# Scores in two bank pairs of their own, rotations a step on, statistics ahead of sums, whitening bias on GpSimd, indexed writes spread

## The diff under test

S has the bank pairs 0 and 4 to itself; PT, Q and K share the pair 6, and T moves from bank 3 to bank 2. T, Q and K and the statistics ahead of them are placed a step earlier, and the rotations (now Q_turn and K_turn) are steps of their own, one step behind their matmuls. In ORDER the statistics stand ahead of sum, J stands behind O and S, and Q and K stand behind PT. The tile On has a second buffer in the spare tile. In the whitening, beta and the mean's share are broadcast over 128 partitions by the last small matmul, GpSimd adds this bias to X, and the K=1 bias matmuls are gone. The indexed writes of the second unit of layer 1 go from one step to eight (two writes in each), those of the last unit of layer 0 to every second step.

```diff
--- before.py
+++ after.py
@@ -103,8 +103,8 @@
 
 
 PIECES = BLOCKS * BT
-BLOCK_STEP = {"a_stats": -7, "a_y": -6, "T": -5, "Q": -4, "K": -3, "Q0": -3, "Kb0": -2, "Q1": -1, "Kb1": -1,
-              "V0": 0, "Vm0": 1, "V1": 2, "Vm1": 3, "J": 7, "J_add": 7, "stats1": 7, "rows": 8, "turn": 9}
+BLOCK_STEP = {"a_stats": -8, "a_y": -7, "T": -6, "Q": -5, "Q_turn": -4, "K": -4, "K_turn": -3, "Q0": -3, "Kb0": -2,
+              "Q1": -1, "Kb1": -1, "V0": 0, "Vm0": 1, "V1": 2, "Vm1": 3, "J": 7, "J_add": 7, "stats1": 7, "rows": 8, "turn": 9}
 UNIT_STEP = {"logits": 10, "route": 11, "gates": 11, "place": 12, "list": 13}
 PIECE_STEP = {"S": -1, "max": 0, "sub": 0, "exp": 0, "sum": 1, "norm": 1, "PT": 2, "O": 3}
 PUT_STEP = 12
@@ -119,13 +119,13 @@
 
 HEAD1 = {0: 0, 1: 1, 2: 2, 3: 3, 4: 8, 5: 10, 6: 16, 7: 18}
 ROUTE1 = (3, 5, 16, 24)
-PUT1 = {0: tuple([4] * 8), 1: tuple([6] * 8), 2: tuple(19 + j for j in range(8)), 3: tuple(27 + 2 * j for j in range(8))}
+PUT1 = {0: tuple([4] * 8), 1: tuple(8 + j for j in range(8)), 2: tuple(19 + j for j in range(8)), 3: tuple(27 + 2 * j for j in range(8))}
 TILE1 = 8
 
-ORDER = ("up", "Vm0", "Vm1", "J", "O", "S", "V0", "V1", "dn", "out", "xt", "ht", "T",
-         "a_y", "Kb0", "Kb1", "rows", "route", "white", "max", "J_add", "sub", "sum", "Q", "K", "exp", "Q0", "Q1", "norm",
-         "a_stats", "yc", "sum0", "stats1", "turn", "logits", "gates", "place", "list", "put",
-         "PT", "split", "fold_w", "fold", "c_stats", "yturn", "mean", "cov")
+ORDER = ("up", "Vm0", "Vm1", "O", "S", "J", "V0", "V1", "dn", "out", "xt", "ht",
+         "a_y", "Kb0", "Kb1", "rows", "route", "white", "max", "sub", "J_add", "stats1", "a_stats", "Q_turn", "K_turn", "sum", "exp",
+         "Q0", "Q1", "norm", "yc", "sum0", "T", "turn", "logits", "gates", "place", "list", "put",
+         "PT", "Q", "K", "split", "fold_w", "fold", "c_stats", "yturn", "mean", "cov")
 
 
 def tile_steps(layer, at):
@@ -153,7 +153,7 @@
         for name, s in UNIT_STEP.items():
             yield last + s, name, 2 * u + 1 if name == "logits" else u
         for j in range(UNIT):
-            yield last + PUT_STEP + j, "put", u * UNIT + j
+            yield last + PUT_STEP + (2 * j if u == 3 else j), "put", u * UNIT + j
     for e in range(E):
         yield SPLIT_STEP[e], "split", e
         yield FOLD_AT + FOLD_GAP * e - 2, "fold_w", e
@@ -197,11 +197,10 @@
 LAYER0, MIDDLE, LAYER1 = in_order(first_layer()), in_order(between()), in_order(second_layer())
 
 
-PAIR_BANKS, COV_BANKS = (0, 4, 6), (4, 5, 6, 7)
-UP_BANKS, WHITE_BANKS = (0, 7), (6, 4)
-BANK = {"T": 3, "V0": 3, "V1": 3, "turn": 3, "O": 2, "J": 3, "logits": 2, "place": 2, "xt": 1, "ht": 5, "dn": 4, "fold": 6}
-TURNS = {"S": PAIR_BANKS, "PT": PAIR_BANKS, "Q": PAIR_BANKS, "K": PAIR_BANKS, "up": UP_BANKS, "white": WHITE_BANKS,
-         "yturn": COV_BANKS, "mean": COV_BANKS, "cov": COV_BANKS}
+PAIRED = {"S": (0, 4), "PT": (6,), "Q": (6,), "K": (6,)}
+COV_BANKS, UP_BANKS, WHITE_BANKS = (4, 5, 6, 7), (0, 7), (6, 4)
+BANK = {"T": 2, "V0": 3, "V1": 3, "turn": 3, "O": 2, "J": 3, "logits": 2, "place": 2, "xt": 1, "ht": 5, "dn": 4, "fold": 6}
+TURNS = {**PAIRED, "up": UP_BANKS, "white": WHITE_BANKS, "yturn": COV_BANKS, "mean": COV_BANKS, "cov": COV_BANKS}
 SIDE, NEWTON0, NEWTON1 = 3, 6, 7
 
 
@@ -220,7 +219,7 @@
         needs[name, i] = [(b, filled[b])] if filled[b] else []
         table[name, i] = (b, filled[b])
         filled[b] += 1
-        if TURNS.get(name) is PAIR_BANKS:
+        if name in PAIRED:
             pair_end[b + 1] = filled[b]
             if single_end[b + 1]:
                 needs[name, i].append((b + 1, single_end[b + 1]))
@@ -334,11 +333,15 @@
         mean_c, cov, covd, sig, N1, tmpn = (matrices[:, k, :] for k in range(6))
         Pm = matrices[:, 6:8, :]
         N2, whiten = covd, cov
-        brow = sb("brow", [1, P])
+        brow = sb("brow", [P, P])
 
         def features(i):
 
             return Wh[0][:, i, :].bitcast(F32)
+
+        def on(n):
+
+            return On if n % 2 else spare[:, 0:BLOCK]
 
         def sx(p):
 
@@ -389,7 +392,7 @@
         y_out = [sem(f"y_out{k}") for k in range(FLIGHTS)]
         xh_sb, sg_sb = sem("xh_sb"), sem("sg_sb")
         fetched_in = [sem(f"fetched_in{k}") for k in range(4)]
-        x_sum, stored = sem("x_sum"), sem("stored")
+        x_sum, x_beta, stored = sem("x_sum"), sem("x_beta"), sem("stored")
 
 
         TRACE_STEP, FIRST_STEP = 10, 13
@@ -567,7 +570,7 @@
                 if i > 0:
                     wait_full(pool, "S", BT * i - 3 + 2 * h)
                 pool.tensor_tensor(Q[:, at], tq[:, 0, at], tq[:, 1, at], ALU.add).then_inc(q_m, 1)
-            if name == "K":
+            if name == "K_turn":
                 wait_freed(pool, "K", i)
                 pool.tensor_tensor(kr, tk[:, 0, :], tk[:, 1, :], ALU.add).then_inc(k_r, 1)
             if name == "norm":
@@ -577,6 +580,11 @@
                     .then_inc(p_nrm, 1)
             if name == "stats1":
                 pool_power("m", i)
+            if name == "white":
+                if i == 0:
+                    pool.wait_ge(brow_sb, 1)
+                pool.wait_ge(y_sb["c"], BT * (i + 1))
+                pool.tensor_tensor(xb(i), xb(i), over_tiles(brow[:, :]), ALU.add).then_inc(x_beta, 1)
             if name == "c_stats":
                 pool_power("c", i)
             if name == "route":
@@ -696,7 +704,7 @@
                                bank[:, b:b + 2, :].rearrange("p b n -> p (b n)"), ACT.Copy).then_inc(free("PT", i), 1)
             if name == "O":
                 k, b = i % BT, wait_full(act, "O", i)
-                act.activation(On[:, k * P:(k + 1) * P], bank[:, b, 0:P], ACT.Copy).then_inc(free("O", i), 1)
+                act.activation(on(i // BT)[:, k * P:(k + 1) * P], bank[:, b, 0:P], ACT.Copy).then_inc(free("O", i), 1)
 
             if name == "rows":
                 u, rows = i // 2, unit_rows(i // 2)
@@ -839,10 +847,10 @@
                     dve.wait_ge(ld_small, 16)
                     dve.wait_ge(abias_ps, 1)
                     v.tensor_tensor(att_bias[:, :], bank[:, SIDE, 0:P], par("proj_bias"), ALU.add).then_inc(abias_sb, 1)
-            if name == "Q":
+            if name == "Q_turn":
                 after(dve, q_m, 2 * i)
                 rotate("Q", i, tq, 0, q_t)
-            if name == "K":
+            if name == "K_turn":
                 after(dve, k_bd, 8 * i)
                 rotate("K", i, tk, 2, k_t)
             if name == "max":
@@ -871,6 +879,7 @@
                 v.tensor_tensor(xb(i), xb(i), bank[:, b, :].rearrange("p (t c) -> p t c", t=BT), ALU.add)\
                     .then_inc(free("J", i), 1)
             if name == "white":
+                dve.wait_ge(x_beta, i + 1)
                 b = wait_full(dve, "white", i)
                 v.tensor_tensor(xb(i), xb(i), bank[:, b, :].rearrange("p (t c) -> p t c", t=BT), ALU.add)\
                     .then_inc(free("white", i), 1)
@@ -1113,7 +1122,7 @@
                                            scalar=rstrace[:, 0:1], in1=par("gamma"), op0=ALU.mult, op1=ALU.mult)\
                 .then_inc(wh_ready, 1)
             dve.wait_ge(newton_ps, 3 * (NEWTON_STEPS - 1) + 4)
-            nc.vector.tensor_tensor(brow[:, :], bank[0:1, NEWTON1, 0:P], par("beta")[0:1, :], ALU.add).then_inc(brow_sb, 1)
+            nc.vector.tensor_tensor(brow[:, :], bank[:, NEWTON1, 0:P], par("beta"), ALU.add).then_inc(brow_sb, 1)
             for name, i in LAYER1:
                 dve_step(name, i)
             for i in range(BLOCKS):
@@ -1198,16 +1207,14 @@
                 b = pe_claim("J", i)
                 for k in range(BT):
                     wait_freed(pe, "O", BT * i + k)
-                    last = mm(bank[:, b, k * P:(k + 1) * P], On[:, k * P:(k + 1) * P], wo[:, :], start=True, stop=True)
+                    last = mm(bank[:, b, k * P:(k + 1) * P], on(i)[:, k * P:(k + 1) * P], wo[:, :], start=True, stop=True)
                 last.then_inc(fill_done("J", i), 1)
             if name == "white":
                 b = pe_claim("white", i)
                 if i == 0:
                     pe.wait_ge(brow_sb, 1)
                 for k in range(BT):
-                    o = bank[:, b, k * P:(k + 1) * P]
-                    mm(o, features(i)[:, k * P:(k + 1) * P], whiten, start=True, stop=False)
-                    last = mm(o, ident[0:1, 0:1].to_broadcast([1, P]), brow[:, :], start=False, stop=True)
+                    last = mm(bank[:, b, k * P:(k + 1) * P], features(i)[:, k * P:(k + 1) * P], whiten, start=True, stop=True)
                 last.then_inc(fill_done("white", i), 1)
 
             if name == "turn":
@@ -1337,7 +1344,8 @@
                 pe.wait_ge(newton, FIRST_STEP + 4 * it + 3)
                 mm(bank[:, NEWTON0, 0:P], N1, N2, start=True, stop=True).then_inc(newton_ps, 1)
             pe.wait_ge(wh_ready, 2)
-            mm(bank[0:1, NEWTON1, 0:P], minus_mean[:, 0:1], whiten, start=True, stop=True).then_inc(newton_ps, 1)
```

(2 more changed lines are left out.)

## The program it belongs to

```python
def reference(x, ...):
    x = x + _L0_conv_ref(_ln_c(x), ...)    # dilated window attention, 64 tokens, 16 heads of 8, 2-D rotary
    t = _to_tokens(x)
    t = t + _L0_ffn_ref(_ln_t(t), ...)     # 8 experts, top 2, silu(x w1) * (x w3) @ w2
    x = _from_tokens(t, x)
    x = x + _L1_conv_ref(_ln_c(x), ...)    # whitening of 4 groups of 32 channels, * gamma + beta
    t = _to_tokens(x)
    t = t + _L1_ffn_ref(_ln_t(t), ...)     # 8 experts, top 2, with biases
    return _from_tokens(t, x)

# in the attention
    q = _rope2(q.reshape(-1, WH, WW, HD)).reshape(B__, HEADS, N, HD) * SCALE
    k = _rope2(k.reshape(-1, WH, WW, HD)).reshape(B__, HEADS, N, HD)
    attn = jax.nn.softmax(jnp.einsum('bhnd,bhmd->bhnm', q, k), axis=-1)
    out = jnp.einsum('bhnm,bhmd->bhnd', attn, v)

# in the whitening
    for _ in range(ITERS):
        P = (3.0 * P - P @ P @ P @ sig) / 2.0
    whiten = P / jnp.sqrt(tr)
    fhat = jnp.einsum('gmk,gkn->gmn', whiten, fg)
    return out * gamma + beta
```

## The kernel as it stood

| | before |
|---|---|
| median of three runs | 981.93 us |
| profiled execution | 979.6 us, span 977.8 us |
| mean granted TensorE clock | 0.769 |
| TensorE busy | 633.1 us (65%) |
| VectorE busy | 451.2 us (46%) |
| ScalarE busy | 351.8 us (36%) |
| GpSimd busy | 411.4 us (42%) |

### Profiler output for the unedited kernel

How to read it: one execution, slowest core, us unless ns; L and a number is a source line. 1 busy time by engine, 2 the same in 40 slices (tenths; PEclk the granted TensorE clock), 3 DMA queues, 4 the chain that set the end, 5 groups by cost and what they waited for, 6 DMA issues and landing times. The chain is left out here.

```text
span 977.8 us, 16467 instructions
## 1 busy us (share of the span) xinstructions
PE 633.1 (65%) x5276; PEld 455.4 (47%) x5276; DVE 451.2 (46%) x1258; ACT 351.8 (36%) x861; POOL 411.4 (42%) x409
## 2 busy tenths in 40 slices
PE   2566757675667575664888883659418686777770
PEld 1133434534444354553555562647316565555550
DVE  1454555556565674521333334733423626333444
ACT  1343535343443343531444452313203333333440
POOL 2343442335453464776333333201374246763440
PEclk9658678676867787886999996675555856899995
DMA  6000039999900002223333304100035201536417
GB/s 258 22 1 13 11 53 145 144 144 145 136 16 12 13 24 67 61 71 94 95 104 82 98 26 146 35 0 1 19 70 93 59 28 41 127 82 96 91 34 259
DMA packets 81203, 73.72 MB, mean 75 GB/s; under 512 B 9263, under 2 KB 70840, under 8 KB 80736
## 3 DMA queue, kind: packets, MB, share of 16 engines
q1 hardware_dynamic: 71792, 54.51, 29.9%
q0 software_dynamic: 8896, 17.47, 5.5%
q10 hardware_dynamic: 432, 0.68, 0.2%
HBM read 35.37 MB, written 38.16 MB: 75 GB/s over the span
## 5 line engine op out<-in xcount | busy, mean ns | idle before, releaser
L597 POOL DMA_INDIRECT results<-work,rowbuf x142 | 138.1, 972 | 185.9 <-DVE work L911 77.3
L904 DVE SCALAR_TENSOR_TENSOR work<-work,rowbuf,bank 128x256 f32<-128x256 f32 x142 | 68.2, 480 | 171.4 <-ACT work L730 167.2
L1259 PE MATMUL bank<-Wh,xl 128*128 x142 | 76.9, 541 | 87.7 <-DVE xl L898 46.6
L1274 PEld LDWEIGHTS bank<-W,work 128*128 128x128 f32 x568 | 91.8, 213 | 40.0 <-issue 30.4
L1274 PE MATMUL bank<-W,work 128*128 x568 | 102.2, 308 | 7.7 <-DVE work L911 5.1
L730 ACT ACTIVATE work<-bank 128x256 f32<-128x256 f32 x142 | 54.4, 383 | 142.5 <-PE bank L1261 142.3
L1171 PE MATMUL bank<-Kbd,Q 32*64 32x256 f32 x512 | 58.8, 540 | 57.4 <-DVE Sx L857 45.6
L1259 PEld LDWEIGHTS bank<-Wh,xl 128*128 128x128 f32 x142 | 29.8, 210 | 110.2 <-issue 110.0
L576 POOL TENSOR_TENSOR Sx<-Sx,srec 128x1024 f32<-128x1024 f32 x24 | 45.6, 1901 | 71.3 <-DVE srec L867 71.2
L612 POOL DMA_INDIRECT region<-rows_a,where x64 | 63.1, 985 | 27.7 <-issue 23.6
L1193 PE MATMUL bank<-PT,Vm 64*32 64x64 f32 x2048 | 43.2, 245 | 40.8 <-ACT PT L695 32.7
(11 more groups left out here) (226 smaller groups left out, 1313.5 us busy)
## 6 DMA issues: line engine op xcount, KB each, us to landing
region<-pad SPq DMA_DIRECT2D x16, 1040.0 KB, 24.9
rowbuf<-region SPq DMA_DIRECT2D x142, 65.0 KB, 2.8
fetched<-results SPq DMA_DIRECT2D x16, 512.0 KB, 4.4
spare<-w1gv_dram SPq DMA_DIRECT2D x8, 640.0 KB, 4.0
spare<-b_dram SPq DMA_DIRECT2D x71, 64.0 KB, 5.4
results<-work,rowbuf POOLq DMA_INDIRECT x142, 2.3
work<-w_dram SPq DMA_DIRECT2D x8, 256.0 KB, 2.8
W<-w_dram SPq DMA_DIRECT2D x2, 1024.0 KB, 12.2
```

The lines of the kernel that those rows point to most:

```text
L597: pool.indirect_dma_start(results[layer], bass.IndirectOffsetOnAxis(ap=at, axis=0), ysb[:, T % YRING, :], None, bounds_check=PAIRS - 1, oo ...
L904: v.scalar_tensor_tensor(out=hh[:, i % 2, :], in0=sg[:, i % 2, :], scalar=rowbuf[:, i % RING, GATE_AT:GATE_AT + 1], in1=bank[:, b, FF:2 * FF],
L1259: mm(bank[:, b, :], low, wh, start=True, stop=False)
L1274: last = mm(bank[:, b, 0:P], hT[:, i % 2, ft * P:(ft + 1) * P], W2[layer][:, bass.ds(experts[i] * FT + ft, 1), :].rearrange("p a n -> p (a ...
```

## Timing with the edit

The edit saved 5.8% of the run time.

| | before | after |
|---|---|---|
| median | 985.0 us (10 runs, 979.5 to 993.0) | 927.5 us (10 runs, 923.8 to 937.2) |
| profiled execution's span | 977.8 us | 923.4 us |
| mean granted TensorE clock | 0.769 | 0.801 |
| TensorE busy | 633.1 us | 584.5 us |
| VectorE busy | 451.2 us | 450.6 us |

The ratio is 0.9419, 95% interval 0.9378 to 0.9459: 5.8% faster. All ten runs of before have a median 3 us above that of the first three (981.93 us). Some executions of a kernel show a lower granted clock and take longer, and the ratios in this document leave most of these out, the one of 941.2 us of the changed kernel among them. The 54.4 us between the two profiled spans divide by stages like this; the borders are the starts of the first and last score matmul, tile transpose, covariance transpose and whitening matmul.

A forecast was written before the change was run, and what follows sets the result against it. In the attention no engine is full; engines wait for each other in a fixed order. 981.9 - 22 (idle before scores) - 16 (whitening bias) + 6 (indexed writes) = 950 us, 8 times in 10 between 918 and 973 us.

The forecast's parts named there:

- half of TensorE's 44.8 us of idle time in front of the scores, -22 us: Attention: with two bank pairs for the scores, half of TensorE's 44.8 us wait for the subtraction goes, -22 us.
- The cost that was named: Attention: transposes share a pair with Q and K, so wait for late rotations; rotations already wait for TensorE, 27.1 us for Q.
- The strongest way to the other side: Attention: the shared pair costs two 4 us stalls in each of eight blocks, 64 us, ending near 1008 us.
- The whitening bias, -16 us: Whitening: bias matmuls disappear, GpSimd adds the bias beside the matmuls; 10 us before 722 us, 6 us among expert tiles.
- The indexed writes, +6 us: Second unit's indexed writes: the last now stands behind the sixth tile's output, delaying the ninth tile's transpose, +6 us.

## Looking back

### Why the prediction was right in its range and wrong in its reason

The kernel came from 985.0 to 927.5 us. The forecast was 950 us, with 918 to 973 as its range, so the direction and the range held. The largest term did not, and that the time fell into the range is in part luck: the attention gave 61.8 us where 22 were taken, and the two stretches of expert tiles lost 22.9 us where nothing was taken, 6 us being added for the indexed writes and 6 taken off for the bias.

**The main cause.** Most of the gain comes from the new placing of the projections Q and K and their rotations, above all from placing each rotation one step behind its matmul. The new banks and this placing alone brought the kernel to 905.2 us (ratio 0.922), the new banks without it only to 967.7 us (0.9891). The whole change with projections and rotations put back took 972.2 us by the median of ten scattered runs (954.9 to 981.6), 45 us more than the change; its profiled execution had a score stage 32.3 us longer. VectorE works through a fixed list. Before, it came to the rotation while TensorE was still at work on that projection, and stood in front of it, 14 times and up to 7.7 us long, 60.4 us in all; maximum and subtraction of the next piece stood behind it in the list. The timeline of VectorE in the kernel before (start, us, engine line op, idle before) shows one:

```profile
296.11 0.25 DVE L867 RECIPROCAL srec<-ssum 128x16 f32<-128x16 f32 x1
301.89 1.41 DVE L816 SCALAR_TENSOR_TENSOR tq<-bank,S,C 128x512 f32<-128x512 f32 x2 [5.53 <-PE bank L1150]
```

In the changed kernel it looks like this: the matmul is done when the list comes to the rotation, which follows its predecessor without a gap.

```profile
204.12 0.17 DVE L810 TENSOR_SCALAR var_a<-mv_a 128x4 f32<-128x4 f32 x1
204.21 1.41 DVE L824 SCALAR_TENSOR_TENSOR tq<-bank,S,C 128x512 f32<-128x512 f32 x2
205.54 1.21 DVE L871 TENSOR_REDUCE ssum<-spare 128x16 f32<-128x1024 f32 x1
```

From the first to the last score matmul VectorE is busy 183.5 us of 317.8 before and 181.5 us of 256.0 after: the same work with fewer gaps. The windows of this stage before and after (length, busy time of PE, PEld, DVE, ACT and POOL, granted clock, DMA share, GB/s) show a second part:

```profile
34.70:352.50 317.80, 211.73 (x2970) 133.62 (x2974) 183.54 (x364) 130.46 (x282) 128.31 (x105) 0.73 0.49 66
33.50:289.50 256.00, 191.13 (x2970) 120.74 (x2970) 181.53 (x364) 128.45 (x282) 129.54 (x106) 0.79 0.60 83
```

TensorE is idle 41.2 us less, and the same 2970 matmuls take 20.6 us less at the higher clock; the two make up the 61.8 us. No run holds the clock still, so what the order would have given without it stays open. The Trainium skill, page "PSUM — Partial Sum Buffer", section "Engine vs sequencer instructions", says that the queues of ScalarE, VectorE and GpSimd are strict FIFO; the trace agrees, as nothing of VectorE's list starts in the 5.53 us.

**The step that failed: half of TensorE's 44.8 us of idle time in front of the scores, -22 us.** The prediction took the longest idle time of TensorE in the stage for the price of the bank sharing. With the new banks alone this wait was gone, and the stage went only from 317.8 to 311.2 us, the kernel from 980.7 to 967.7 us; with the scores back on one pair and the transposes on another in the changed kernel it returned with 31.0 us, and the kernel took 926.4 us, as long as the changed one. So most of this idle time had no price of its own. The section "Optimization Strategy" of the Trainium skill's page "Perfetto Trace Analysis" says that a gap repeated for a stretch on the engine that should be saturated can mean too few SBUF or PSUM buffers; here the gap did come from the banks, as it went with the new ones, but closing it took off about 1% of the time.

**The cost that was named was the gain.** The prediction saw VectorE's waits for the rotations, 27.1 us for Q in its window, and put them down as a danger, because a transpose would have to wait for a rotation behind the statistics. With a step between matmul and rotation these waits fell from 60.4 to 17.5 us, and TensorE waited 4.4 us for Q's rotation in front of the transposes. The strongest way to the other side, two stalls of 4 us in each block, did not occur; by the prediction's own terms it would have ended at 1014 us and not at 1008. The stage gave 61.8 us where 22 were taken.

**The whitening bias, -16 us: right.** The bias matmuls went, and the prediction took 10 us for the head, the stretch of the second layer in front of its expert tiles, and 6 us for the tiles. With them put back the kernel took 941.2 us, 13.7 us more, and they made the head 12.3 us longer (66.9 against 54.6 us) and the tile stage 3.8 us (241.8 against 238.0 us).

**The indexed writes, +6 us: right in kind, too small.** With the writes of the second unit of layer 1 back in one step the kernel took 910.4 us instead of 927.5 us, and the tile stage of the second layer 223.1 instead of 238.0 us. The prediction let the last write follow closely behind the sixth tile's output, so that 9.2 us less a few us of TensorE's work remained. In the trace the last write starts at 696.78 us, 4.8 us after TensorE ran out of work at 691.97 us, since the writes stand between the outputs in GpSimd's list; 7.4 us later the ninth tile's transpose starts. That makes the 12.2 us.

**A cost that was missed: the writes of the first layer's last unit.** They were spread over every second step, and the prediction gave them no term. VectorE's work on the folded weights needs a load that waits for all of these writes. VectorE's timeline in the changed kernel:

```profile
401.60 0.41 DVE L963 TENSOR_SCALAR spare<-spare 8x512 f32<-8x512 f32 x1 [22.71 <-DMA spare<-gv_bias_dram]
```

The last of these writes starts at 387.31 us, eight further writes of GpSimd follow, and the load starts at 399.95 us. TensorE stood idle for 26.2 us there. In the kernel before VectorE waited 0.2 us for this load, and TensorE's longest idle time in the stage was 12.1 us, just ahead of it. The first layer's tile stage took 237.0 to 239.1 us in all profiled kernels with the spread writes and 230.3 to 231.6 us in the three with the old ones. No run undid this part alone, so the 5 to 9 us are read from traces and not shown by an experiment.

**What stays open.** The statistics in front of the sums, J behind the scores and the second tile On were not run by themselves. Their worth depends on the rotations. With the new banks and the new placing but without them the score stage took 249.9 us; with all of them it took 244.4 to 256.0 us, though the attention of these kernels differed in nothing but one bank assignment or not at all: beside the new placing their share is within this spread. Where the rotations stood in the step of their matmuls, the stage took 288.3 us with them and 311.2 us without, 22.9 us less, in one profiled execution each.

The whole change is also not the best kernel measured: the new banks and the placing alone took 905.2 us, so the rest of the change cost 22 us on balance; 14.9 us lie in the spread writes of the second layer.

### What to carry to other kernels

When every engine walks a fixed list, look first for an instruction that waits for work issued in its own step, and put a step between producer and consumer: here a new placing of that kind was worth about 60 of 980 us and added no work. A long idle time of one engine is a price only if something waits for that engine; check what its consumers were waiting for in the same stretch. Gains of this kind do not add up: what removes one wait can be worth 20 us or nothing, depending on the wait beside it. Writes that a load waits for should not be spread until that load becomes late for its user: in the second layer this turned free time into a stall of 12.2 us, and the traces of the first layer point the same way.

### What was not expected of the hardware

The granted TensorE clock differed between orders of the same matmuls: in the score stage it was 0.73 before, 0.69 with the new banks alone, 0.75 with the rotations put back, 0.79 with the whole change and 0.81 with banks and placing alone. It rose where the stage became much shorter, but it fell with the banks alone, where the stage became 6.6 us shorter; why is open. With the banks alone TensorE was busy 226.8 us with the matmuls that took 188.4 us with the rotations placed as well, so 38.4 of the 61.3 us between these two stages are shorter matmuls. One score matmul took 374 ns at the shortest and 684 ns at the longest in the changed kernel, with a median of 425 ns; before, the median was 629 ns.
